# Earlier copies of the row tiles on ScalarE, relu in place of elu's minimum, and a split first expert product

## The diff under test

- At the end of an iteration ScalarE copies the heads of the feed-forward rows first, then does the norm of the next group, and then copies the heads of the next group's attention rows, which had been the first work of the next iteration.
- VectorE forms the rests of the feed-forward rows at the end of the iteration, after three tiles of the feed-forward output and before the residual and the moments of its first half; it had done so at the start of the next iteration.
- The minimum of elu, min(x + b, 0), was an operation of VectorE; ScalarE now forms relu(-x - b) and takes the exponential with scale -1.
- In an expert's group of three tiles TensorE makes the first two of eight chunks of the first product in two parts, over two tiles and then over the third.
- In the expert stage ScalarE, VectorE and GpSimd loop over 8 experts with a computed buffer index, where they had looped over 4 pairs with two copies of the body.

```diff
+EARLY = 2
...
-        up_hi = [sb(f"up_hi{s}", [P, KD, H], F32R) for s in (0, 1)]
...
+        up_hi_both = sb("up_hi", [P, 2, KD, H], F32R)
...
+        def other(both, e, parts=slice(None)):
+            return both[:, bass.ds((e + 1) % 2, 1), parts, :].rearrange("p s m d -> p (s m) d")
+
+        def experts(eng):
+            return nc.Fori(0, E, engines=[eng.engine], head_slot={eng.engine: 0})
...
+            def up_part(u, m, width, w, units):
+                hid = slice(P * m, P * m + P)
+                banks = up_bank[width]
+                rows_ = slice(P * units.start, P * units.stop)
+                product(banks[m % len(banks)][:, rows_], lambda k: (up_hi[w][:, k, hid], up_lo[w][:, k, hid]),
+                        lambda k: (rt_hi[:, k, rows_], rt_lo[:, k, rows_]), KD) \
+                    .then_inc(s["l1_done"], units.stop - units.start)
+
             def expert_up(u, width, w):
-                pe.wait_ge(s["rt_hi_done"], u + width)
-                pe.wait_ge(s["rt_lo_done"], u + width)
+                pe.wait_ge(s["rt_hi_done"], u + TWO)
+                pe.wait_ge(s["rt_lo_done"], u + TWO)
+                split = EARLY if width == THREE else 0
+                pe.wait_ge(s["relu_done"], u * MH)
+                for m in range(split):
+                    up_part(u, m, width, w, slice(0, TWO))
+                if split:
+                    pe.wait_ge(s["rt_hi_done"], u + THREE)
+                    pe.wait_ge(s["rt_lo_done"], u + THREE)
+                for m in range(split):
+                    up_part(u, m, width, w, slice(TWO, THREE))
...
-                for m in range(MH):
+                for m in range(split, MH):
...
+            # ScalarE
+            def attention_rows(a):
+                act.wait_ge(s["v_done"], a * 2)
+                head(xt1_hi, TP, "t1_done", "t1_hi", a * KD)
+
             def iteration(i, A, F, G, NEXT, first=False):
                 if A:
-                    act.wait_ge(s["v_done"], i * 2)
-                    head(xt1_hi, TP, "t1_done", "t1_hi", i * KD)
-                if A:
+                    act.wait_ge(s["qk_done"], i + 1)
+                    act.activation(elu[:], AT[0][:], ACT.Relu, bias=qkb[:, 2:3], scale=-1.0).then_inc(s["elu_min"], 1)
                     act.wait_ge(s["elu_min"], i + 1)
-                    act.activation(elu[:], elu[:], ACT.Exp).then_inc(s["elu_exp"], 1)
+                    act.activation(elu[:], elu[:], ACT.Exp, scale=-1.0).then_inc(s["elu_exp"], 1)
...
-                if NEXT and not first:
-                    norm_h(i + 1, G and [i - 1])
                 if A:
                     act.wait_ge(s["ff1_done"], i * MH)
                     head(xt2_hi, [AT[1], AT[2]], "t2_done", "t2_hi", i * KD)
+                if NEXT:
+                    if not first:
+                        norm_h(i + 1, G and [i - 1])
+                    attention_rows(i + 1)
...
-            with act.Fori(0, E // 2) as pair:
-                for w in (0, 1):
-                    e = pair * 2 + w
-                    act.activation(up_hi[1 - w][:], raw_up[:], ACT.Copy).then_inc(s["up_hi_ready"], 1)
+            with experts(act) as e:
+                act.activation(other(up_hi_both, e), raw_up[:], ACT.Copy).then_inc(s["up_hi_ready"], 1)
...
+            # VectorE
-            def elu_min(a):
-                dve.wait_ge(s["qk_done"], a + 1)
-                V.tensor_scalar(elu[:], AT[0][:], qkb[:, 0:1], 0.0, ALU.add, ALU.min).then_inc(s["elu_min"], 1)
...
-            def ffn_out(f):
+            def ffn_tiles_out(f):
                 dve.wait_ge(s["x2_stored"], f * 32)
                 dve.wait_ge(s["res_ready"], f + 1)
                 for t in range(NT - 1):
                     tile_out(f, t)
-                    if t == TT - 1:
-                        add_residual(f, 0)
+
+            def first_half_out(f):
+                add_residual(f, 0)
                 stats_x2(f, 0)
...
             def iteration(i, A, F, G, NEXT, first=False):
-                if F:
-                    rest(xt2_hi, xt2_lo, [AT[1], AT[2]], "t2_hi", "t2_lo", i - 1)
                 if G:
                     tile_out(i - 2, NT - 1)
...
-                if A:
-                    elu_min(i)
...
                 if F and A:
-                    ffn_out(i - 1)
+                    ffn_tiles_out(i - 1)
+                if A:
+                    rest(xt2_hi, xt2_lo, [AT[1], AT[2]], "t2_hi", "t2_lo", i)
+                if F and A:
+                    first_half_out(i - 1)
```

More of the change, by code:

```diff
@@ L84, in adaln_moe_program @@
         wvo_hi, wvo_lo = (sb(f"wvo_{s}", [P, KD, D], F32R) for s in ("hi", "lo"))
-        up_hi = [sb(f"up_hi{s}", [P, KD, H], F32R) for s in (0, 1)]
-        up_lo = [sb_marked(f"up_lo{s}", [P, KD, H], F32R) for s in (0, 1)]
-        down_hi = [sb(f"down_hi{s}", [P, MH, D], F32R) for s in (0, 1)]
-        down_lo = [sb_marked(f"down_lo{s}", [P, MH, D], F32R) for s in (0, 1)]
+        up_hi_both = sb("up_hi", [P, 2, KD, H], F32R)
+        up_lo_both = sb_marked("up_lo", [P, 2, KD, H], F32R)
+        down_hi_both = sb("down_hi", [P, 2, MH, D], F32R)
+        down_lo_both = sb_marked("down_lo", [P, 2, MH, D], F32R)
+        up_hi, up_lo, down_hi, down_lo = ([both[:, s_] for s_ in (0, 1)]
+                                          for both in (up_hi_both, up_lo_both, down_hi_both, down_lo_both))
         FFN = 1
@@ L107, in adaln_moe_program @@
         LN1W, LN1B, LN2W, LN2B, VB = (slice(KD * n, KD * n + KD) for n in range(5))
-        qkb = sb("qkb", [P, 2])
+        qkb = sb("qkb", [P, 3])
         f1b = sb("f1b", [P, MH])
@@ L201, in adaln_moe_program @@
         wmod_raw = sb_over("wmod_raw", [P, KD, 6 * D], "act_lo")
-        first_up = sb_over("first_up", [P, KD, H], "up_lo0")
+        first_up = sb_over("first_up", [P, KD, H], "up_lo")
         first_down = sb_over("first_down", [P, MH, D], "elu")
-        xr = sb_over("xr", [P, NT, D], "down_lo0")
+        xr = sb_over("xr", [P, NT, D], "down_lo")
         u = xn1
@@ L403, in load_rows @@
                         .then_inc(s["rows_loaded"], 16)
-            with sp.Fori(0, E) as e:
+            with experts(sp) as e:
                 pairs, odd, units = expert(sp, e)
@@ L681, in _ @@
             t1(0, first=True)
-            pe.wait_ge(s["wprep"], 6)
+            pe.wait_ge(s["wprep"], 7)
             iteration(0, True, False, False, True, first=True)
@@ L727, in expert_up @@
                         pe.wait_ge(s["y_ready"], u)
[L728 to L731, removed]
+                    up_part(u, m, width, w, slice(0, width))
             def expert_down(u, width, w):
@@ L896, in iteration @@
                     head(xt2_hi, [AT[1], AT[2]], "t2_done", "t2_hi", i * KD)
+                if NEXT:
+                    if not first:
+                        norm_h(i + 1, G and [i - 1])
+                    attention_rows(i + 1)
             norm_h(0)
             mod_copies(1)
+            attention_rows(0)
             iteration(0, True, False, False, True, first=True)
@@ L935, in expert_tile @@
                     src = banks[m % len(banks)][:, 0:P * width]
-                    act.wait_ge(s["l1_done"], u * MH + width * (m + 1))
+                    early = TWO * (EARLY - 1 - m) if width == THREE and m < EARLY else 0
+                    act.wait_ge(s["l1_done"], u * MH + width * (m + 1) + early)
                     if m == 0:
@@ L945, in _ @@
             rows_head(TWO)
-            with act.Fori(0, E // 2) as pair:
-                for w in (0, 1):
-                    e = pair * 2 + w
-                    pairs, odd, units = expert(act, e)
-                    act.wait_ge(s["up_loaded"], e * 16 + 16)
-                    act.activation(up_hi[1 - w][:], raw_up[:], ACT.Copy).then_inc(s["up_hi_ready"], 1)
[L955 to L960, removed]
+            with experts(act) as e:
+                pairs, odd, units = expert(act, e)
+                act.wait_ge(s["up_loaded"], e * 16 + 16)
+                act.activation(other(up_hi_both, e), raw_up[:], ACT.Copy).then_inc(s["up_hi_ready"], 1)
+                act.wait_ge(s["relu_done"], units * MH)
+                act.activation(b1_cur[:], b1_all[:, bass.ds(e, 1), :].rearrange("p e m -> p (e m)"), ACT.Copy) \
+                    .then_inc(s["act_step"], 1)
+                act.wait_ge(s["act_step"], e + 1)
+                alone(act)
+                tiles_of(act, pairs, odd, units, lambda u, width, i: expert_tile(u, width))
         @block.vector
@@ L1157, in _ @@
             settle()
+            step(V.tensor_scalar(qkb[:, 2:3], qkb[:, 0:1], -1.0, None, ALU.mult))
             V.tensor_scalar(qkb[:, 1:2], qkb[:, 0:1], 1.0, None, ALU.add).then_inc(s["wprep"], 1)
+            settle()
+            dve.sem_inc(s["wprep"], 1)
             for k in range(KD):
@@ L1167, in _ @@
             V.tensor_copy(next_slot[:], slot_base[:]).then_inc(s["bias_ready"], 1)
-            dve.wait_ge(s["wprep"], 6)
+            dve.wait_ge(s["wprep"], 7)
```

(41 more changed lines are left out.)

## The program it belongs to

```python
h = _layernorm(x) * (1 + ca) + sa
# attention part, on h as 4 sequences of length 1024 each (features F = 64)
Q = elu(linear(LN(h), q)) + 1; K = elu(linear(LN(h), k)) + 1; V = linear(LN(h), v)
h = h + linear(causal_linear_attention(Q, K, V), o)
h = h + linear(gelu(linear(LN(h), f1)), f2)          # 256 -> 1024 -> 256
x = x + ga * h
h = _layernorm(x) * (1 + cb) + sb
# expert part: the two best of 8 by the gate, weights from a softmax
y = sum_e weight_e * (relu(h @ w1[e].T + b1[e]) @ w2[e].T + b2[e])   # 256 -> 1024 -> 256
x = x + gb * y
```

## Baseline

| | before |
|---|---|
| device time, median of 3 | 887.92 us |
| the profiled execution | 889.11 us |
| its span | 887.5 us |
| mean granted TensorE clock | 0.936 |
| TensorE matmul busy | 781.5 us (88%) |
| VectorE busy | 634.0 us (71%) |
| ScalarE busy | 422.9 us (48%) |
| GpSimd busy | 312.7 us (35%) |

### Profiler output for the unedited kernel

The page is one execution under the profiler, slowest core; times in us unless marked ns, Lnnn a source line. Parts: engine busy times, 40 slices in busy tenths (PEclk is TensorE's granted clock), DMA queues, the critical chain, the costliest instruction groups (busy, mean ns, idle before and its releaser), DMA issues.

```text
span 887.5 us, 18489 instructions
## 1 busy us (share of the span) xinstructions
PE 781.5 (88%) x5470; PEld 718.4 (81%) x5471; DVE 634.0 (71%) x1832; ACT 422.9 (48%) x867; POOL 312.7 (35%) x272
## 2 busy tenths in 40 slices
PE   4889998989898989861899999899997999999983
PEld 2667886868787878661899999899986999999983
DVE  6789998989898987773565765676647665556663
ACT  0445645454545444610556456445554555546550
POOL 1231225252525252544321432443226322223433
PEclk8889998989999989985899999999999899999987
DMA  8500203030303031126332433344324423232533
GB/s 266 160 24 1 71 2 120 0 120 0 120 0 120 0 120 52 69 95 222 87 49 36 96 89 49 77 125 89 51 42 120 120 43 48 48 54 40 138 87 87
DMA packets 52106, 69.60 MB, mean 78 GB/s; under 512 B 7536, under 2 KB 44400, under 8 KB 52080
## 3 DMA queue, kind: packets, MB, share of 16 engines
q0 software_dynamic: 18336, 35.93, 17.9%
q1 hardware_dynamic: 33168, 32.81, 12.1%
q10 hardware_dynamic: 576, 0.54, 0.2%
HBM read 44.78 MB, written 25.53 MB: 79 GB/s over the span
## 4 chain that ended last, share of the span: by engine, by line
PE 68%; DVE 14%; issue 9%; DMA 2%; ACT 2%; POOL 1%; DVEq 1%; SPq 1%; POOLq 0%; ACTq 0%
PE ff L427 8%; PE ff L429 7%; PE ff L428 7%; PE at L427 4%; PE at L429 4%; PE at L428 4%; PE at L743 4%; PE at L741 4%; PE at L742 4%; PE yp L741 3%; PE yp L742 3%; PE yp L743 3%; DVE stats L1013 3%; PE tp L707 2%; PE at L607 1%
## 5 line engine op out<-in xcount | busy, mean ns | idle before, releaser
L1739 POOL DMA_INDIRECT out<-xn,tok_u x70 | 122.2, 1746 | 253.9 <-DVE xn L1534 248.1
L1513 DVE TENSOR_TENSOR act_lo<-r_ring,act_hi 128x256 fp32r<-128x256 f32 (+1 forms) x256 | 116.9, 470 | 91.9 <-ACT act_hi L941 89.2
L427 PE MATMUL ff<-xt_hi,up_hi 128*128 128x256 f32 (+2 forms) x408 | 143.2, 351 | 39.2 <-DVE xt_lo L1182 13.8
L940 ACT ACTIVATE r_ring<-ff,b_cur 128x256 f32<-128x256 f32 (+1 forms) x140 | 73.2, 523 | 155.4 <-PE ff L429 148.6
L429 PE MATMUL ff<-xt_hi,up_lo 128*128 128x256 f32 (+2 forms) x408 | 137.0, 336 | 0.0
L428 PE MATMUL ff<-xt_lo,up_hi 128*128 128x256 f32 (+2 forms) x408 | 136.5, 335 | 0.0
L427 PEld LDWEIGHTS ff<-xt_hi,up_hi 128*128 128x128 f32 x408 | 79.8, 196 | 56.1 <-issue 39.2
L741 PE MATMUL at<-down_hi,act_hi 128*128 128x256 f32 x304 | 86.1, 283 | 0.0
L742 PE MATMUL at<-down_lo,act_hi 128*128 128x256 f32 x304 | 86.1, 283 | 0.0
L743 PE MATMUL at<-down_hi,act_lo 128*128 128x256 f32 x304 | 86.1, 283 | 0.0
L429 PEld LDWEIGHTS ff<-xt_hi,up_lo 128*128 128x128 f32 x408 | 79.8, 196 | 5.9
(11 more groups left out here) (292 smaller groups left out, 2246.4 us busy)
## 6 DMA issues: line engine op xcount, KB each, us to landing
hob<-slots SPq DMA_DIRECT2D x72, 132.0 KB
raw_down<-in_w POOLq DMA_DIRECT2D x9, 1024.0 KB, 6.7
raw_up<-in_w POOLq DMA_DIRECT2D x9, 1024.0 KB, 5.3
xa<-in_x SPq DMA_DIRECT2D x18, 256.0 KB, 4.0
out<-x SPq DMA_DIRECT2D x16, 256.0 KB
xr<-in_x SPq DMA_DIRECT2D x14, 256.0 KB, 3.5
slots<-pad_rows SPq DMA_DIRECT2D x8, 264.0 KB, 5.4
out<-xn,tok_u POOLq DMA_INDIRECT x70, 3.9
```

The costliest lines, as they stand in the source:

```text
L427: pe.matmul(dst, lh, rh, start=(k == 0), stop=False)
L940: act.activation(r_ring[:, m, 0:P * width], src, ACT.Relu, bias=b1_cur[:, m:m + 1])
L1513: V.tensor_tensor(r_lo[:, m, 0:P * width], r_ring[:, m, 0:P * width], r_hi[:, m, 0:P * width].bitcast(F32), ALU.subtract).then_inc(s["r_sp ...
L1739: G_.indirect_dma_start(out.rearrange("b n d -> (b n) d"), bass.IndirectOffsetOnAxis(ap=tok_u[:, t:t + 1], axis=0), y[:, t, :], None, boun ...
```

## Measured

Run time went down by 1.6%.

| | before | after |
|---|---|---|
| device time, median | 888.04 us (4 runs, 885.26 to 888.27) | 873.72 us (4 runs, 871.45 to 876.43) |
| ratio after / before | | 0.9839, 95% interval 0.9807 to 0.9871 |
| span of the profiled execution | 887.5 us | 870.7 us |
| mean granted TensorE clock | 0.936 | 0.951 |
| start of the first transposes of the expert stage | 423.00 us | 413.93 us |

The kernel is faster by 14.3 us in the medians and by 16.8 us in the two profiled executions. The last two rows divide the 16.8 us of this pair of executions by the stage in which they arose: 9.1 us in the first stage, 7.7 us among the experts. The pair lies 2.5 us further apart than the medians, so each share is uncertain by about as much.

A forecast was written before the change was run, and what follows sets the result against it. Where first-stage iterations meet, no engine is full and a chain of ScalarE and VectorE was taken to bound the kernel. The sum was 887.9 - 13 (first stage) - 4 (experts), about 871 us, range 860 to 884.

The forecast's parts named there:

- 13 us for the first stage: First-stage iteration boundaries: about 2.2 us saved at each of six boundaries, giving 13 us.
- 4 us for the experts: Expert stage: two chunks on the first two thirds cover most of TensorE's five 9.3 us waits in three-tile groups; 4 us saved.
- TensorE's first feed-forward chunk 3 us earlier: First-stage boundary: the product starts right behind the next attention rows' transposes, near 271.8 us instead of 274.86, 3 us earlier.
- what makes it earlier: First-stage boundary: ScalarE's copy can start near 267.4 us and VectorE's split of feed-forward rows be done near 270 us.
- The end of the attention rows' split 1.2 us earlier: First-stage boundary: that split ends near 275 us instead of about 276.2; 1.2 us an iteration kept for certain.
- The clock: Behind the idle stretch at first-stage boundaries: granted clock 0.57 for 4 us lost 1.7 us of work; half comes back.
- Taking the minimum off VectorE: First stage: relu on ScalarE takes one operation off VectorE, busy 7.2 of 8 us there; no separate saving given.
- The price of the smaller matmuls: Three-tile expert groups: the split costs twelve more weight loads and small products each time, an estimated 0.5 us.
- The single expert loop moves nothing: Expert stage: the single loop moves nothing on TensorE's path; no saving counted.
- The way to slower: First-stage boundaries: residual and moments delay the attention rows' split by 2.72 us at each of six; 900 us, slower 0.06.

## Review

### Why the prediction was right, and where its steps were off

**The whole.** The forecast was 871 us, between 860 and 884, and faster; the kernel took 873.72 us where it had taken 888.04. That the time came so near was partly luck: of the two terms of the forecast, 13 us for the first stage was too much and 4 us for the experts too little, and the two errors nearly cancel. Two causes carry the gain, each shown by a run. In the first stage it is that VectorE splits the feed-forward rows (forms their rests) ahead of the moments and of the loop's end, and no longer just ahead of the attention rows' split: with that one split moved back the kernel took 880.50 us, and 872.58 us without that move (both with the residual add back at its old place). In the expert stage it is the divided product of the three-tile groups: with it undivided the kernel took 881.23 us, against 873.72. The two differences, 7.9 and 7.5 us, come to a little more than the 14.3 us of the whole, within what the runs scatter. In the traces the first stage with the split moved back still ended 3.7 us sooner than in the kernel before (419.30 against 423.00 us), which the medians do not show; whether another part of the change has a small share in it is open.

**TensorE's first feed-forward chunk 3 us earlier: right.** It now starts 0.84 us after the transposes of the attention rows begin, where it was 4.20 us. But the 3 us were not needed: with the residual add back ahead of the split the chunk came only 1.7 us earlier than before, counted from the first tile of the feed-forward output, and the kernel took 872.58 us all the same.

**The step that failed: what makes it earlier.** The prediction held that ScalarE's copy ahead of the norm and VectorE's split ahead of the residual add do it. Neither is seen to matter. With the residual add back ahead of the split the kernel took 872.58 us, and with ScalarE's norm ahead of the copy besides, 873.72 us. In the kernel before ScalarE was done with the copy at 271.56 us and VectorE came to it at 273.34 us, so VectorE was what TensorE waited for. ScalarE's copy of the attention rows, which the change also moved forward, was not put back in any run; in the kernel before it had begun at 272.88 us, while VectorE came to those rows at 274.87 us. What counts is that between the two splits there are now the moments and the loop's end, into which TensorE's chunk fits; the residual may stand on either side.

**The end of the attention rows' split 1.2 us earlier: too much.** Counted from the first tile of the feed-forward output, it came at 276.15 - 266.95 = 9.20 us before and at 268.52 - 260.10 = 8.42 us after, 0.8 us. The slow operation had been looked for only in its old place: the residual add, 2.72 us before, is back to 0.69 us, but the multiplication ahead of it now stands beside GpSimd's add and takes 2.03 us. With the residual first the split ended as late as before, 269.81 - 260.60 = 9.21 us, and the time was no worse, so the gain does not rest on this term.

**The clock: right in kind.** The prediction counted on half of the work lost to the low clock behind the wait. The query product, 0.43 us from matmul to matmul before, mostly runs at 0.23 us. Over five iterations the granted clock went from 0.95 to 0.98; with the residual add first it was 1.00, and 0.96 with the split moved back. Together with the chunk done ahead this brings VectorE's step on queries and keys 2.3 us forward.

**13 us for the first stage: mis-sized, 9.1 us in the traces.** With the whole expert stage of the kernel before put back, all executions together gave 6.5 us (881.19 against 887.65 us). The term was 2.2 us at each of six boundaries; the five iterations that can be compared gained 1.1, 2.2, 2.1, 1.9 and 0.9 us, 1.6 us on average. Of the parts of the term, the 1.2 us "for certain" from the attention rows' split was 0.8 us or nothing. Why two of the iterations gained so little stays open. VectorE now waits 4.5 us for GpSimd's scatter of the previous group, which was not foreseen, but this does not explain it: kernels whose VectorE waited 0.7, 6.0 and 5.4 us there took 211.0, 211.1 and 212.0 us for the five iterations, and the changed kernel 212.7. Taking the minimum off VectorE, which the prediction counted on, could not be told from nothing (875.28 us with it put back).

**4 us for the experts: mis-sized, 7.7 us measured.** The price of the smaller matmuls, guessed at 0.5 us, is 0.8 us (24 of them in 2.9 us instead of 12 in 2.1 us). From the third tile's transposes to the next pair's, each of four groups is 0.9 us shorter (10.3 to 9.5 us), 3.4 us together. The other two begin an expert with no pair ahead, and are 2.6 us (12.7 to 10.1) and 3.4 us (14.2 to 10.8) shorter. That makes 9.4 us, of which 1.7 us was lost again elsewhere, 1.4 us of it between the transposes of the first two pairs (11.9 us where it was 10.4). This division was read from the traces and not run by itself. The kernel before waited 2.23 and 2.50 us in the two, and behind the wait its matmuls ran at about half clock. These are windows over the last such group, of the kernel before and of the changed one, with the granted clock third from the end:

```profile
852.00:856.00 4.00, 2.30 (x7) 2.31 (x8) 3.92 (x5) 0.00 (x0) 3.52 (x2) 0.63 0.07 7
856.00:860.00 4.00, 4.00 (x14) 4.00 (x14) 1.29 (x3) 2.24 (x5) 0.00 (x0) 0.51 0.91 291
```

```profile
838.00:842.00 4.00, 3.03 (x26) 2.86 (x26) 4.00 (x3) 0.97 (x3) 3.80 (x2) 1.00 0.20 27
842.00:846.00 4.00, 4.00 (x25) 4.00 (x24) 2.88 (x8) 4.00 (x9) 0.27 (x1) 1.00 0.77 229
```

The level of half speed is 1.2 of 2.4 GHz. For the experts the prediction counted the wait and not the clock behind it.

**The single expert loop moves nothing: right in the sum.** With the loops over pairs put back and the product undivided the kernel took 881.19 us, with the product undivided alone 881.23 us, and the expert stage 464.0 us in both. Within it something does move: between the transposes of the first two pairs lie 11.9 us in that kernel and in the changed one, which have the single loop, and 10.1 and 10.4 us in the two with loops over pairs. Where the 1.8 us between the two kernels with the undivided product comes back was not looked into.

**The way to slower did not come.** It was that the query product would wait longer, because the residual and the moments delay the attention rows' split. They do stand ahead of the attention rows' split now, but they had stood ahead of it before too, and their order changes VectorE's sum little.

### What to carry to other kernels

When one engine prepares two operands for two products, look at what stands between the two preparations: put there the work that nobody waits for, so that the first product runs while it is done, instead of preparing both back to back. When a wait covers only a part of an operand, the product over the part that is there can be made first, even at the price of more small matmuls. Count with a wait the slow clock behind it. A new wait on another engine, as VectorE's for the scatter here, is no loss until a run shows it.

### What the runs showed of the hardware

- A VectorE operation with two operands in SBUF that started beside GpSimd's add of 2.4 us ended 0.55 us after that add, whichever operation it was: the residual add ended at 271.38 us (GpSimd at 270.83) in the kernel before, the multiplication at 264.33 us (GpSimd at 263.78) in the changed one. Each takes 0.69 us alone. The splits, with one operand in PSUM and one in SBUF, took their usual 0.64 us each beside the same add. The Trainium skill, "SBUF — State Buffer", in the part on who interferes with whom, says that a VectorE instruction with two SBUF inputs contends with a GpSimd instruction that reads SBUF, and one with at most one such input does not. The trace agrees in both halves.
- About the same idle time cost less clock in two parts. In the changed kernel, with one wait of 2.60 us ahead of it, the query product began at full clock, and its last matmul took 0.41 us to the next one (269.90 to 270.31 us). With the residual add put first the waits were 1.40 and 1.50 us, and the product stayed at 0.23 us. The clock over the five iterations was 0.98 and 1.00. The total time did not differ measurably.
